# A fused vision and text layer: the prologue with other loads, banks and order, and two weights moved into image 0

**Profiler page.** One profiled execution on the slowest core, in us unless ns is written; L12 is line 12 of the kernel. 1 busy time (PEld: TensorE's weight loads), 2 busy tenths in 40 slices (PEclk: granted clock), 3 DMA queues, 4 the chain that ended last, 5 costly groups with the idle time before them and its releaser, 6 DMA issues.

```text
span 1592.6 us, 40257 instructions
## 1 busy us (share of the span) xinstructions
PE 1537.0 (97%) x11985; PEld 1506.5 (95%) x11985; DVE 1141.5 (72%) x3048; ACT 960.6 (60%) x2748; POOL 800.2 (50%) x1573
## 2 busy tenths in 40 slices
PE   4699999999999999999999999999999999999987
PEld 4699999999999999999999999999999999999986
DVE  3677777776767777677777777777676777767674
ACT  3466665675666666566666666567566666656553
POOL 1245545554644654554564554555464465455453
PEclk9799999999999999999999999999999999999998
DMA  6110212110121211112111021212012121111000
GB/s 171 45 42 17 60 48 58 47 52 27 36 61 49 57 46 36 40 41 61 49 49 45 20 58 47 58 45 53 22 41 61 49 57 46 33 43 42 30 19 16
DMA packets 44159, 74.78 MB, mean 47 GB/s; under 512 B 7060, under 2 KB 41176, under 8 KB 41432
## 3 DMA queue, kind: packets, MB, share of 16 engines
q1 hardware_dynamic: 44120, 74.28, 17.7%
HBM read 47.85 MB, written 17.89 MB: 41 GB/s over the span
## 4 chain that ended last, share of the span: by engine, by line
PE 84%; DVE 7%; issue 3%; ACT 3%; POOL 2%; DMA 1%; DVEq 0%; POOLq 0%; ACTq 0%; SPq 0%
PE attention L617 13%; PE attention L618 12%; PE attention L619 12%; PE feed_forward L755 11%; PE feed_forward L756 11%; PE transposing L622 9%; PE feed_forward L787 5%; PE feed_forward L790 5%; PE transposing L641 3%; PE attention L733 1%; DVE x_T L1275 1%; DVE feed_forward_parts L1403 1%; ACT z_norm L1067 1%; ACT patches_T_hi L1017 1%; POOL rstd L478 1%
## 5 line engine op out<-in xcount | busy, mean ns | idle before, releaser
L533 POOL TENSOR_TENSOR hid_T_lo<-feed_forward_parts,hid_T_hi 128x256 fp32r<-128x256 f32 (+1 forms) x384 | 296.5, 780 | 96.5 <-ACT hid_T_hi L1017 91.9
L1403 DVE TENSOR_TENSOR feed_forward_parts<-feed_forward_parts,feed_forward 128x256 f32<-128x256 f32 (+1 forms) x378 | 162.4, 430 | 91.6 <-PE feed_forward L756 79.8
L755 PE MATMUL feed_forward<-z_T_hi,w_up_T_hi 128*128 128x256 f32 (+1 forms) x756 | 220.7, 310 | 0.0
L755 PE MATMUL feed_forward<-z_T_hi,w_gate_T_hi 128*128 128x256 f32 (+1 forms) x756 | 213.8, 301 | 0.0
L1394 DVE SCALAR_TENSOR_TENSOR feed_forward_parts<-feed_forward_parts,feed_forward 128x256 f32<-128x256 f32 (+1 forms) x378 | 163.6, 433 | 66.8 <-ACT feed_forward_parts L1105 63.0
L787 PE MATMUL feed_forward<-w_down_T_hi,hid_T_hi 128*128 128x256 f32 (+1 forms) x846 | 208.0, 286 | 1.7 <-POOL hid_T_lo L533 1.7
L473 POOL TENSOR_TENSOR minus_mean<-mean_var,minus_one 128x2 f32<-128x2 f32 (+1 forms) x128 | 25.1, 196 | 364.6 <-DVE mean_var L1356 319.3
L790 PE MATMUL feed_forward<-w_down_T_hi,hid_T_lo 128*128 128x256 f32 (+1 forms) x846 | 204.8, 282 | 0.0
L756 PE MATMUL feed_forward<-z_T_lo,w_up_T_hi 128*128 128x256 f32 (+1 forms) x756 | 203.8, 288 | 0.0
L756 PE MATMUL feed_forward<-z_T_lo,w_gate_T_hi 128*128 128x256 f32 (+1 forms) x756 | 203.5, 288 | 0.0
L1017 ACT ACTIVATE hid_T_hi<-feed_forward_parts 128x256 fp32r<-128x256 f32 (+1 forms) x384 | 164.5, 428 | 64.5 <-DVE feed_forward_parts L1403 64.4
(11 more groups left out here) (183 smaller groups left out, 4859.0 us busy)
## 6 DMA issues: line engine op xcount, KB each, us to landing
raw_pixels<-in_x SPq DMA_DIRECT2D x32, 1176.0 KB
out_h<-result SPq DMA_DIRECT2D x64, 256.0 KB, 2.1
x_rem_stacked<-x_split_rem_hi SPq DMA_DIRECT2D x128, 32.0 KB, 1.9
h<-in_txt SPq DMA_DIRECT2D x64, 60.0 KB, 1.7
x_rem_stacked<-x_split_rem_lo SPq DMA_DIRECT2D x64, 32.0 KB, 2.1
h_rem_next<-in_txt SPq DMA_DIRECT2D x64, 17.0 KB
result<-x_norm_rem_next SPq DMA_DIRECT2D x16, 68.0 KB
h_rem<-h_rem_next SPq DMA_DIRECT2D x16, 68.0 KB
```

The lines of the kernel that those rows point to most:

```text
L533: nc.gpsimd.tensor_tensor(hidT[1][:, c, 0:ff_cols], hid[HID(m_par, c)][:, 0:ff_cols], hidT[0][:, c, 0:ff_cols].bitcast(F32), ALU.subtract) ...
L755: nc.tensor.matmul(dst, weights[0], right[0], start=start, stop=False)
L1403: nc.vector.tensor_tensor(hid[HID(m_par, c)][:, 0:ff_cols], ga[c % 2][:, 0:ff_cols], (bank or fb[(2 * c + 1) % 3])[:, 0:ff_cols], ALU.mult ...
```

**Timings so far.**

| what | value |
|---|---|
| kernel before, median of 3 runs | 1594.09 us |
| profiled execution, its own time | 1594.42 us |
| its span in the profile | 1592.6 us |
| TensorE busy, of the span | 1537.0 us (97%) |
| VectorE, ScalarE, GpSimd busy | 1141.5, 960.6, 800.2 us |
| mean granted TensorE clock | 0.987 |
| TensorE waits for the first pixels to be moved | 10.3 us |
| TensorE waits for low parts of the patches ahead of fills, in the first 81 us | 7.1 us |

**Reference program.**

```python
# x (64, 3, 224, 224), txt (64, 77, 256), float32
# W_embed (768, 256), Wq, Wk, Wv (256, 256), float32
# w_gate, w_up (768, 256), w_down (256, 768), int32 in -127..127
def _L0_tok_ref(raw_pixels, W_embed, b_embed, pos_embed):   # patches of 16 x 16, 14 x 14 of them
    patches = raw_pixels.reshape(B, C, NP_SIDE, PATCH, NP_SIDE, PATCH)
    patches = patches.transpose(0, 2, 4, 1, 3, 5).reshape(B, NUM_PATCHES, PATCH_DIM)
    x = jnp.einsum('bnd,de->bne', patches, W_embed) + b_embed
    return x + pos_embed
def _L0_attn_ref(x, Wq, Wk, Wv):
    q, k, v = (jnp.einsum('bsd,ed->bse', x, W) for W in (Wq, Wk, Wv))
    attn = jax.nn.softmax(jnp.einsum('bqd,bkd->bqk', q, k), axis=-1)
    y = jnp.einsum('bqk,bkd->bqd', attn, v) + x
    return y / jnp.linalg.norm(y, axis=-1, keepdims=True)
def _L0_ffn_ref(x, w_gate, w_up, w_down):                   # weights times 1/127
    h = jax.nn.silu(jnp.einsum('bsd,hd->bsh', x, wg)) * jnp.einsum('bsd,hd->bsh', x, wu)
    return jnp.einsum('bsh,dh->bsd', h, wd)
h = jnp.concatenate([_L0_tok_ref(x, ...), txt], axis=1)     # 196 + 77 = 273 tokens
h = h + _L0_attn_ref(_layernorm(h), Wq, Wk, Wv)
h = h + _L0_ffn_ref(_layernorm(h), w_gate, w_up, w_down)
```

**Modification.** Ahead of slot 0: the first pixels are loaded in two halves and moved by ScalarE and VectorE side by side; the six fills go to six banks; the embedding weights are loaded and split in two parts behind the fills; image 0 is embedded alone (196 columns a product in place of 392), image 1 after it; Wq with Wk, Wv and the gate go through the `fb` banks. The cast of gate from int32 is made by ScalarE, of up and down by GpSimd, in place. The transposes and splits of up and down stand inside slot 0, as do all six fills of the second pair; slot 0 has a program of its own on each engine. `keep_warm` is called with 0 times, so that it gives no instruction. The diff, cut:

```diff
+    FIRST_USES = ("h", "probs0", "probs1", "probs2", "x0", "x1", "fill0", "fill1", "fill2", "fill3", "fill4", "fill5")
...
+    USE_H = 0
+    USE_X = 1
+    BEFORE = USE_X + DC
+    WQK, WV, GATE, UP, DOWN = 0, 1, 2, 5, 8
+    W_GROUPS = 11
...
-        wint = res_all[:].rearrange("p a d -> p (a d)").bitcast(I32)
+        w_ffn = [res_all[:].rearrange("p a d -> p (a d)"), wstage[1], res_all[:].rearrange("p a d -> p (a d)")]
...
+        FIRST_BANKS = (fb[0], fb[1], fb[2], tp[0], tp[1], ab[2])
...
+        W_PARTS = [flat(wqk), flat(wvT)] + [[part[:, g * 512:(g + 1) * 512] for part in flat(w)]
+                                            for w in (wgT, wuT, wdT) for g in range(3)]
...
-            sp.dma_start(raw[:, :], x_rows[0:px_rows, :]).then_inc(px_loaded, 16)
-            sp.dma_start(wstage[1][:, :].rearrange("p (c d) -> p c d", d=dim),
-                         w_embed.rearrange("(c p) d -> p c d", p=P)).then_inc(w_loaded[3], 16)
+            for half in range(2):
+                at = slice(half * px_cols // 2, (half + 1) * px_cols // 2)
+                sp.dma_start(raw[:, at], x_rows[0:px_rows, at]).then_inc(first_loaded[half], 16)
+            sp.sem_inc(px_loaded, 16)
+            sp.sem_inc(px_moved, MOVES)
             sp.sem_inc(stored_rem, 16 * QUAD)
+            for part, done in enumerate((w_loaded[3], w_loaded[7])):
+                rows = slice(part * channels * P, (part + 1) * channels * P)
+                sp.dma_start(wstage[1][:, part * channels * dim:(part + 1) * channels * dim]
+                             .rearrange("p (c d) -> p c d", d=dim),
+                             w_embed[rows, :].rearrange("(c p) d -> p c d", p=P)).then_inc(done, 16)
             sp.dma_start(wstage[0][:, 0:DC * dim].rearrange("p (c d) -> p c d", c=DC),
                          wq.rearrange("(c p) d -> p c d", p=P)).then_inc(w_loaded[0], 16)
             sp.dma_start(wstage[0][:, DC * dim:2 * DC * dim].rearrange("p (c d) -> p c d", c=DC),
                          wk.rearrange("(c p) d -> p c d", p=P)).then_inc(w_loaded[1], 16)
-            sp.dma_start(wstage[0][:, 2 * DC * dim:3 * DC * dim].rearrange("p (c d) -> p c d", c=DC),
-                         wv.rearrange("(c p) d -> p c d", p=P)).then_inc(w_loaded[2], 16)
             sp.dma_start(pos[:, 0, :], pos_embed[0, 0:P, :]).then_inc(pos_loaded, 16)
             sp.dma_start(pos[0:patches1, 1, :], pos_embed[0, P:patches, :]).then_inc(pos_loaded, 16)
             sp.dma_start(bias[:, :], b_embed.rearrange("(o d) -> o d", o=1).to_broadcast([P, dim])
                          ).then_inc(pos_loaded, 16)
             load_text(0, 0)
             load_rem(0)
-            sp.dma_start(wint[:, :].rearrange("p (c d) -> p c d", d=dim),
-                         w_gate.rearrange("(c p) d -> p c d", p=P)).then_inc(w_loaded[4], 16)
-            sp.wait_ge(px_moved, MOVES)
+            sp.dma_start(wstage[0][:, 2 * DC * dim:3 * DC * dim].rearrange("p (c d) -> p c d", c=DC),
+                         wv.rearrange("(c p) d -> p c d", p=P)).then_inc(w_loaded[2], 16)
+            for i, w in enumerate((w_gate, w_up)):
+                if i == 1:
+                    sp.wait_ge(we_split, 2)
+                sp.dma_start(w_ffn[i].bitcast(I32).rearrange("p (c d) -> p c d", d=dim),
+                             w.rearrange("(c p) d -> p c d", p=P)).then_inc(w_loaded[4 + i], 16)
+            for side_ in range(2):
+                sp.wait_ge(first_moved[side_], 2)
             sp.dma_start(raw[:, :], x_rows[px_rows:2 * px_rows, :]).then_inc(px_loaded, 16)
-            sp.wait_ge(w_float, 1)
-            sp.dma_start(wint[:, :].rearrange("p (c d) -> p c d", d=dim),
-                         w_up.rearrange("(c p) d -> p c d", p=P)).then_inc(w_loaded[5], 16)
-            sp.wait_ge(w_float, 2)
-            sp.dma_start(wint[:, :].rearrange("p (c h) -> p c h", h=hidden),
+            sp.wait_ge(w_turned, UP)
+            sp.dma_start(w_ffn[2].bitcast(I32).rearrange("p (c h) -> p c h", h=hidden),
                          w_down.rearrange("(c p) h -> p c h", p=P)).then_inc(w_loaded[6], 16)
...
-            def normalise_x_rem():
-                nc.gpsimd.tensor_scalar(xn_next[:, :], h_next[:, :], rstd[0][0:RROWS, T:T + 1],
-                                        shift[0][0:RROWS, T:T + 1], ALU.mult, ALU.add).then_inc(normed_rem[0], 1)
+            def to_float(i):
+                pool.wait_ge(w_loaded[4 + i], 16)
+                nc.gpsimd.tensor_copy(w_ffn[i], w_ffn[i].bitcast(I32)).then_inc(w_float, 1)
...
+            to_float(1)
...
+                if s.kind == FIRST:
+                    to_float(2)
...
+            def keep_warm(bank, times):
+                for _ in range(times):
+                    turn(bank[:, 0:P], ident[:, :], P)
+
+            def w_bank(g):
+                if g >= len(fb):
+                    pe.wait_ge(w_split, g - len(fb) + 1)
+                return fb[g % len(fb)]
+
+            def transpose_group(g, blocks):
+                bank = w_bank(g)
+                for i, src in enumerate(blocks):
+                    done = turn(bank[:, i * P:(i + 1) * P], src, P)
+                done.then_inc(w_turned, 1)
+
+            def transpose_ffn(g):
+                i = (g - GATE) // 3
+                pe.wait_ge(w_float, i + 1)
+                rows, across = (HC, DC) if g < DOWN else (DC, HC)
+                blocks = [w_ffn[i][:, (q * across + c) * P:(q * across + c + 1) * P]
+                          for c in range(across) for q in range(rows)]
+                at = 4 * ((g - GATE) % 3)
+                transpose_group(g, blocks[at:at + 4])
+
+            def first_fill(j):
+                lo, hi = FILL[j % 3]
+                half = j // 3
+                if lo < grid // 2:
+                    pe.wait_ge(first_moved[0], half + 1)
+                if hi > grid // 2:
+                    pe.wait_ge(first_moved[1], half + 1)
+                for g in range(lo, hi):
+                    done = turn(FIRST_BANKS[j][:, (g - lo) * px_rows:(g - lo + 1) * px_rows],
+                                pix[:, g, half * HALF:(half + 1) * HALF], px_rows)
+                done.then_inc(first_filled, 1)
+
+            def embed_one(image, f, dst):
+                for c in range(channels):
+                    if image == 0 and f == 0 and 2 * c + 1 >= channels:
+                        pe.wait_ge(we_split, 2)
+                    at = (image * channels + c) * patches
+                    for half in range(2):
+                        done = mm3(dst[:, 0:patches], [w[:, 2 * c + half, f * P:(f + 1) * P] for w in we],
+                                   [p[:, half, at:at + patches] for p in patT],
+                                   c == 0 and half == 0, c == channels - 1 and half == 1)
+                done.then_inc(embedded if image else first_embedded, 1)
...
             pe.wait_ge(ident_set, 2)
-            pe.wait_ge(consts_set, 1)
+            keep_warm(ab[0], 0)
             for j in range(FILLS):
-                fill(j, 0, j, j % 2)
+                if j == FILLS // 2:
+                    keep_warm(ab[0], 0)
+                first_fill(j)
+            keep_warm(ab[0], 0)
+            pe.wait_ge(first_split, FILLS)
             pe.wait_ge(we_split, 1)
-            embed(0, FILLS)
+            for f in range(DC):
+                embed_one(0, f, ab[f])
             pe.wait_ge(w_loaded[0], 16)
             pe.wait_ge(w_loaded[1], 16)
             st = wstage[0]
-            pe.wait_ge(tp_split, USE_WQK - 1)
             for d in range(DC):
                 for e in range(DC):
-                    done = nc.tensor.matmul(tp[USE_WQK % 2][:, d * dim:(d + 1) * dim],
+                    done = nc.tensor.matmul(w_bank(WQK)[:, d * dim:(d + 1) * dim],
                                             st[:, e * dim + d * P:e * dim + (d + 1) * P],
                                             st[:, (DC + e) * dim:(DC + e + 1) * dim],
                                             start=e == 0, stop=e == DC - 1)
-            done.then_inc(transposed, 1)
+            done.then_inc(w_turned, 1)
+            pe.wait_ge(consts_set, 1)
+            pe.wait_ge(first_emb_out, DC)
+            transpose_embedding(0, None, USE_H, USE_H % 2)
+            embed_one(1, 0, EMB)
             pe.wait_ge(w_loaded[2], 16)
-            transpose_group(USE_WV, [st[:, (2 * DC + e) * dim + c * P:(2 * DC + e) * dim + (c + 1) * P]
-                                     for c in range(DC) for e in range(DC)])
+            transpose_group(WV, [st[:, (2 * DC + e) * dim + c * P:(2 * DC + e) * dim + (c + 1) * P]
+                                 for c in range(DC) for e in range(DC)])
             pe.wait_ge(emb_out, 1)
-            embed(1, None)
-            transpose_embedding(0, DC, USE_H, USE_H % 2)
-            for j in range(HALF_FILLS):
-                fill(j, 1, USE_FILLS + j, (USE_FILLS + j) % 2)
-
-            def transpose_weights(which, use, rows, blocks_across):
```

(320 more changed lines are left out.)

**Effect.** New time over old: 1.0289, so slower.

The kernel after takes 1640.54 us, the median of 4 runs (1637.39 to 1644.03), against 1594.55 us of the kernel before in the same series (4 runs, 1593.89 to 1595.43): ratio 1.0289, 95% interval 1.0267 to 1.031. It is 46 us slower. The prologue is in fact shorter; the time is lost later, in code that the change does not touch.

What follows compares the result with a forecast made beforehand. The prediction held that TensorE is full in later slots and only the start, a chain of loads, splits and transposes, can shrink: 17.6 less 6.3 is 11.3 us saved, 1594.1 to 1582.8 us, range 1577.5 to 1588.5.

Steps and rivals of the forecast that it cites:

- What ends earlier at the start ends earlier at the end, one for one.: Whole kernel: later slots keep TensorE full, so time saved ahead of them shortens the total by the same amount.
- The embedding products: Start of the prologue: pixels in halves, two engines moving them and six banks bring the first product from 22.0 to near 15 us.
- the transpose of image 0's embedding: Prologue, after the embedding of half the columns: comes near 22 us in place of 33.1, 11 us earlier.
- The first scores: End of the prologue's second stretch, about 13.5 us long: scores at 35.5 us in place of 53.2, 17.6 us earlier.
- Slot 0, the first image's attention: From first scores to branch: grows from 22.2 to 28.5 us by splits and fills, branch at 64 us, not 75.4.
- The issue time at the branch: At the branch behind slot 0: the 4.4 us of issue stay.
- The sum for the prologue: Start to branch: 17.6 us gained by the first scores less 6.3 lost in slot 0, 11.3 us saved.
- The way to the other side that was named: Slot 0: unfilled waits per weight group and low clock through the embedding add 20 us, giving 1597 us; slower had chance 0.03.

**Why the prediction was wrong.**

The main cause: TensorE's loop, 14 passes of 94.6 us each in the kernel before, whose work was not changed, came to lie elsewhere in the program, because the code ahead of it grew by 72 instructions. There it reloads its code in every pass. The packets of the code queue rose from 21 to 138, and TensorE stood still twice at each of the 13 turns from one pass to the next, 22.2 + 18.0 = 40.2 us in all, waiting for no other engine. With 130 instructions added where they are never executed, and nothing else, the new kernel took 1583.08 us in place of 1640.54, and the 138 packets were 21 again. The old kernel, moved by 72 instructions in the same way, took 1650.57 us against 1596.25.

Point by point, what the prediction said:

- "What ends earlier at the start ends earlier at the end, one for one." This is the step that failed. It took all that stands behind the prologue as unchanged since its instructions are, and so gave their place in the program no cost. The branch came 10.1 us earlier, and the time rose by 46 us. In the profiles the kernel with the code moved by 130 instructions spans 1582.1 us and the one without 1635.4, 53.3 us apart. 40.2 us are the stalls; 11.7 us are more TensorE busy time for the same 12021 products (1546.7 to 1535.0 us); together 51.9 us. Nearly all of the 11.7 us, 11.0, lies in the first 30 products behind the 13 turns: 0.5 us at each of the eleven turns where the full clock was granted, and 3.0 and 2.5 us at the two where the granted clock fell to half for 6.8 us (from 216.4 and from 1103.9 us), right after stalls. Without the stalls the full clock stayed through all passes. So the low clock cost some 5 us in this trace, an estimate from these differences. With the loop in its good place the claim held for the rest: that kernel came to the branch and to its end 10.5 us earlier than the old one (spans of 1582.1 and 1592.6 us).
- The embedding products would start near 15 us, and the transpose of image 0's embedding would come near 22. The first was right (15.2), for the second the forecast was 2.4 us too early (24.4 measured; 33.1 before).
- The first scores would come at 35.5 us in place of 53.2. They came at 38.3: the stretch took 13.9 us, as expected (13.5), and the 2.4 us from the step ahead stayed. With the code moved by 130 instructions and the same instructions executed, the transpose came at 23.0 and the scores at 35.2; there the full clock was granted until 42.9 us, while the first trace had half of it from 32.1 to 38.9.
- Slot 0, the first image's attention, would grow from 22.2 to 28.5 us with the transposes and splits of the up and down weights in it. It took 27.1, and the branch at its end came at 65.3 us where 64 was said. The issue time at the branch stayed (4.4 us before, 4.6 after).
- The sum for the prologue was 17.6 us less 6.3, which is 11.3 us saved, and 1582.8 us. The trace of the kernel after has 14.9 less 4.9, that of the kernel moved by 130 instructions 18.0 less 7.5: 10.0 and 10.5 us at the branch, so that the errors of the two terms in part made up for each other. With the loop placed well, the change of work gave 1583.08 us, a ratio of 0.992 (0.9903 to 0.9936) to the kernel before, which took 1596.25 us beside it. That 1583.08 lies so near to 1582.8 is partly luck: these medians are 13.2 us apart, the two profiles 10.5.
- The way to the other side that was named, waits that fill up inside slot 0, did not occur. The slot grew by 4.9 us, not by 20, and the loss lay wholly behind it. The way that did occur had its sign on the page of the old kernel: 21 code packets of 16 KiB in 1592.6 us are too few for 14 passes that load their code each time, so the code was kept between passes. That its place could end this, only the runs showed.

What stays open is the exact bound. By the count in the compiled file, slow were loops that begin 177 instructions into a block (three kernels), fast those at 105 and at 51. That 7 touched blocks of 16 KiB are kept and 8 aren't fits all five, and so does a limit on where in the block the loop may begin; a loop of another length wasn't tried.

**What to carry to other kernels.**

After any edit ahead of a long loop, compare the packets of the code queues and look for idle time that is put down to issue at the loop's turn: code that nobody changed can get slower by its place alone, here by 3.5%. Where that shows, move the loop by code that is never executed and time it again before the change itself is judged; a gain of 0.8% was hidden under a loss of 3.6% (1640.54 by 1583.08 us). If it is the number of touched blocks (of 256 instructions, 7 of them kept) that counts, a loop of at most 1792 - 255 = 1537 instructions would be safe at any place; that is an estimate from these counts and was not run.

**What the runs showed of the hardware.**

- TensorE's code came in packets of 16 KiB (2.26 MB in 138). A loop of 1640 instructions (counted in the compiled file) was kept between passes at one place, with no code packet from 210 to 1440 us, and was loaded again, nine packets from 300 to 400 us, 72 instructions further on.
- The reload showed as two stalls, the first at the branch back (1.7 us on average, 22.2 by 13), the second soon behind it (1.4 us, 18.0 by 13). The rest of the loads ran beside the products, with no stall of TensorE put down to issue there. In the kernel after, two of the 13 turns were followed by 6.8 us at half the clock; the two kernels without stalls had the full clock in all passes.
- Moving by one full block of 256 instructions kept the stalls (20.7 and 17.6 us); moving by 130 took them away.
